# Expert numbers in spare PSUM columns, a later rounding of a residual half, and a reordered start, in a one-core attention, routing and feed-forward kernel

## The chip, the cores and the metric

The kernel runs on one core of one Trainium2 chip. The metric is device time in microseconds. Each core has five engines with queues of their own: TensorE (PE, whose weight loads are listed apart as PEld), VectorE (DVE), ScalarE (ACT), GpSimd (POOL) and SyncE (SP). An engine works through its instructions in program order, and semaphores hold an instruction until others are done.

## The reference

`x` is 64 sequences of 32 tokens with 512 features, all float32. Cut to what matters:

```python
h = einsum('bct,bcd->bdt', x, cond_weights[itok15])         # a 32x32 mix per sequence
# attention: 32 query heads on 8 key/value heads of 16, rotary, causal, softmax
q, k, v = h @ Wq.T, h @ Wk.T, h @ Wv.T
x = x + softmax(rope(q) @ rope(k).T / 4 + causal) @ v @ Wo.T
# routing: two of 8 experts for each token
base   = x @ W.T
logits = x @ Wr.T + 5 * one_hot(itok7)
gates  = softmax over the top 2 of logits, 0 for the others
z      = base + 2 * einsum('bter,bte,eor->bto', x @ A, gates, B)
# feed-forward, linear: bias and a sum of 16 low-rank updates
x = x + z @ F.T + bias + sum_e w_e * (z @ A_e.T) @ Bf_e.T
```

## The kernel before

Every large product is made from float32 operands split into a rounded high part and a low part (`low`, L664, or `subtract`, L297: full value less the rounded one), so that three matmuls give one product (`split_product`, L989). ACT rounds (`..._high`), and DVE or POOL makes the low part (`..._low`).

The 2,048 tokens are 16 tiles of 128 tokens, taken as 8 pairs. A prologue folds the feed-forward into the routing weights (`update_product`, `full_weight`, `full_low`, `fused_product`, `fused_low`), splits the weights (`w2b2_low`, `wo_low`) and prepares pair 0 up to its first two softmaxes. Then `body(k)` runs for k = 0 to 6, and a tail does the rest. Within `body(k)` three pairs are in flight: attention of pair k, mixing, projection and rotary of pair n = k + 1, and the routing and output layers of pair p = k - 1. The order is written out by hand on each engine; all of it is a sequence of calls, in `body` and in the prologue that follows it.

A pair has four attention units u (two per tile). A unit goes PE `scores`, DVE `add_mask` (L696) and `row_max` (L702), POOL `shift` (L302), ACT `exps` (L506), DVE `row_sums` (L706) and `row_inverses` (L710), POOL `normalise` (L307), PE `probs_T` (L1079), ACT `probs_T_copy` (L502), PE `values` (L1094). The rotary of a pair is three rounds j: DVE `rope` (L687, L690), POOL `rope_sum` (L317), ACT `k_high` (L477) or `q_high` (L483), POOL `k_low` or `q_low` (L297), and the key blocks `k_blocks_high` (L492) and `k_blocks_low` (L336).

A residual pair is summed in two halves by DVE (`add_residual`, L720), rounded by ACT (`x1_high`, L516) and its low part is made by POOL (`x1_low`, L297); `output_layers` of the next body reads both. Before, ACT's last instruction of `body(k)` is `x1_high(k, 1)` and POOL's last is `x1_low(k, 1)`.

The routing of a tile: `choose_experts` finds the two best logits (L760 to L762), ACT `gate_exp` makes the exponential and turns their indices into floats (`idxf`, L523), then DVE's `weigh_experts` compares `iota` (0 to 7, a slice of `const` in SBUF) with each index (`first` L768, `second` L769), makes the two weights (`gs` L770, L771) and joins them into `gates` (L772). `gate_hidden` (L780) multiplies them into the hidden part that stands in PSUM, PE transposes that (`transpose_gated`, L1144), ACT and DVE split it, and PE adds the experts' output (`add_experts`, L1152 and L1154).

In PSUM, `b_out0` and `b_out1` are banks of 512 columns; a tile's output layers use columns 0 to 323 of each, and the transposed hidden part columns 324 to 451 of `b_out0`. `b_mix` holds the mixed tokens, `b_o` is the second half of `b_po`. `output_banks` is `b_out` for all tiles but the first tile of the last two pairs.

## Time and profile before

| | us |
|---|---|
| median of 3 runs | 325.29 |
| lowest and highest run | 322.62, 325.41 |
| the profiled execution | 322.29 |
| its span, first to last instruction | 320.6 |
| PE busy in it | 291.3 |
| DVE, POOL, ACT busy in it | 225.8, 182.7, 131.7 |

The profiled execution lies 1.7 us outside its span and 3.0 us below the median of the runs. Engines overlap, so their busy times do not add up; what counts is which wait ends last where PE, the busiest, stands still.

### The profile page before, as it was taken

Reading aid. Unit: us, or ns where it says so; the run is one execution under the profiler, and the core shown is the slowest. Engines: PE = TensorE matmul, PEld = TensorE weight load, DVE = VectorE, ACT = ScalarE, POOL = GpSimd, SP = SyncE. Lnnn points to the kernel's source line nnn. Section 1 sums busy time; section 2 is a strip of 40 time slices with the busy share of each in tenths; the row PEclk is TensorE's granted clock in tenths of the full one; section 3 lists DMA queues with packets and bytes.
Section 4 is the critical chain, followed back from the end, with each engine's and each line's share of the span. In section 5 each row is a group of like instructions: output and inputs, shape, how many; then the busy total and the mean of one; then the engine's idle time right before and its main releaser. Section 6 shows DMA issues by size and latency. Waiting matters only on the chain.

```text
span 320.6 us, 6366 instructions
## 1 busy us (share of the span) xinstructions
PE 291.3 (91%) x2274; PEld 274.2 (86%) x2274; DVE 225.8 (70%) x487; ACT 131.7 (41%) x287; POOL 182.7 (57%) x175
## 2 busy tenths in 40 slices
PE   7896899789969999799979997999979996999995
PEld 6486789688969999799979997999979995988895
DVE  1699567575776687786887688586878687668453
ACT  1566364534641426324642345224642363233320
POOL 4038688949671839373864569174846567375010
PEclk9999999999997999999999999799999999999999
DMA  7951540023102140213112220104011200202001
GB/s 253 407 188 20 141 141 2 11 23 102 35 18 24 42 153 4 31 35 130 44 22 46 99 71 16 18 35 164 7 26 42 67 34 19 49 2 97 34 35 65
DMA packets 33649, 22.06 MB, mean 69 GB/s; under 512 B 21586, under 2 KB 27858, under 8 KB 33234
## 3 DMA queue, kind: packets, MB, share of 16 engines
q1 hardware_dynamic: 31954, 16.11, 17.9%
q10 hardware_dynamic: 1536, 5.53, 4.3%
q8 instruction: 18, 0.29, 0.4%
q14 instruction: 13, 0.11, 0.1%
q0 software_dynamic: 128, 0.02, 0.0%
HBM read 16.40 MB, written 5.24 MB: 68 GB/s over the span
## 4 chain that ended last, share of the span: by engine, by line
DVE 34%; PE 34%; POOL 16%; ACT 6%; issue 6%; DMA 2%; ACTq 1%; DVEq 0%; POOLq 0%
PE b_qkv L993 10%; PE b_s L993 8%; POOL wqkv_raw L302 6%; DVE rope_sin L690 5%; PE b_po L1094 5%; PE b_out L993 5%; DVE rowmax L702 4%; POOL q_sum L317 4%; DVE second L769 3%; DVE gates L772 3%; DVE wqkv_raw L696 3%; DVE rowsum L706 3%; DVE rope_cos L687 3%; ACT wqkv_raw L506 2%; POOL Kbd_lo L336 2%
## 5 line engine op out<-in xcount | busy, mean ns | idle before, releaser
L302 POOL TENSOR_TENSOR wqkv_raw<-wqkv_raw,rowmax 128x512 f32<-128x512 f32 x32 | 33.7, 1052 | 70.6 <-DVE rowmax L702 70.5
L993 PE MATMUL b_qkv<-hT_hi,wqkv_hi 128*128 128x256 f32 x192 | 54.5, 284 | 0.0
L993 PE MATMUL b_qkv<-hT_hi,wqkv_lo 128*128 128x256 f32 x192 | 53.9, 281 | 0.0
L993 PE MATMUL b_qkv<-hT_lo,wqkv_hi 128*128 128x256 f32 x192 | 53.9, 281 | 0.0
L506 ACT ACTIVATE wqkv_raw<-wqkv_raw 128x512 f32<-128x512 f32 x32 | 20.1, 630 | 69.5 <-POOL wqkv_raw L302 69.5
L307 POOL TENSOR_TENSOR wqkv_raw<-wqkv_raw,rowinv 128x512 f32<-128x512 f32 x32 | 33.7, 1054 | 13.6 <-DVE rowinv L710 13.6
L993 PEld LDWEIGHTS b_qkv<-hT_hi,wqkv_hi 128*128 128x128 f32 x192 | 36.2, 189 | 0.8 <-DVE hT_lo L664 0.5
L993 PEld LDWEIGHTS b_qkv<-hT_lo,wqkv_hi 128*128 128x128 f32 x192 | 36.2, 189 | 0.2 <-issue 0.2
L993 PEld LDWEIGHTS b_qkv<-hT_hi,wqkv_lo 128*128 128x128 f32 x192 | 36.2, 189 | 0.0
L336 POOL TENSOR_TENSOR Kbd_lo<-kT_lo,const 128x512 fp32r<-128x512 f32 x32 | 34.2, 1076 | 0.5
L696 DVE TENSOR_TENSOR wqkv_raw<-b_s,const 128x512 f32<-128x512 f32 x32 | 22.1, 689 | 14.7 <-PE b_s L993 14.2
L993 PE MATMUL b_qkv<-oT_hi,wo_hi 128*128 128x256 f32 x112 | 31.6, 282 | 0.0
L993 PE MATMUL b_qkv<-oT_lo,wo_hi 128*128 128x256 f32 x112 | 31.4, 280 | 0.0
L993 PE MATMUL b_qkv<-oT_hi,wo_lo 128*128 128x256 f32 x112 | 31.4, 280 | 0.0
L690 DVE TENSOR_TENSOR rope_sin<-b_qkv,const 64x512 f32<-64x512 f32 (+1 forms) x48 | 28.8, 600 | 1.5
L492 ACT ACTIVATE Kbd_hi<-kT_hi,const 128x256 fp32r<-128x256 f32 x64 | 27.2, 496 | 0.2
L706 DVE TENSOR_REDUCE rowsum<-wqkv_raw 128x16 f32<-128x512 f32 x32 | 21.8, 682 | 7.2 <-ACT wqkv_raw L506 6.9
L993 PE MATMUL b_out<-fw_hi,wfull_lo 128*128 128x324 f32 x112 | 26.8, 313 | 0.0
L993 PE MATMUL b_out<-fw_hi,wfull_hi 128*128 128x324 f32 x112 | 26.4, 313 | 0.0
L702 DVE TENSOR_REDUCE rowmax<-wqkv_raw 128x16 f32<-128x512 f32 x32 | 21.9, 684 | 0.9
L317 POOL TENSOR_TENSOR q_sum<-rope_cos,rope_sin 128x512 f32<-128x512 f32 x16 | 20.6, 1285 | 3.0 <-DVE rope_sin L690 2.0
L297 POOL TENSOR_TENSOR QT_lo<-q_sum,QT_hi 128x512 fp32r<-128x512 f32 x16 | 21.0, 1314 | 0.7 <-ACT QT_hi L483 0.7
(181 smaller groups left out, 795.0 us busy)
## 6 DMA issues: line engine op xcount, KB each, us to landing
xt<-x_dram SPq DMA_DIRECT2D x16, 256.0 KB, 3.6
wfull<-xT_dram SPq DMA_DIRECT2D x8, 512.0 KB, 3.4
out_dram<-afbf_sb SPq DMA_DIRECT2D x16, 256.0 KB, 2.1
wqkv_raw<-wqkv_dram ACTq DMA_DIRECT2D x4, 384.0 KB, 6.5
w2b_raw<-w2b_dram ACTq DMA_DIRECT2D x1, 1280.0 KB, 11.2
afbf_sb<-afbf_dram ACTq DMA_DIRECT2D x1, 1024.0 KB, 5.4
...
```

The lines of the kernel that those rows point to most:

```text
L297: nc.gpsimd.tensor_tensor(dst, full, high.bitcast(F32), ALU.subtract).then_inc(signal, 1)
L302: nc.gpsimd.tensor_tensor(att[:, u % 2], att[:, u % 2], m, ALU.subtract).then_inc(sm["shifted"], 1)
L307: nc.gpsimd.tensor_tensor(att[:, u % 2], att[:, u % 2], r, ALU.mult).then_inc(sm["normed"], 1)
L317: nc.gpsimd.tensor_tensor(dst[:, :], rope_cos[:, 0:width], rope_sin[:, 0:width], ALU.add).then_inc(sm["roped"], 1)
L336: nc.gpsimd.tensor_tensor(Kbd_lo[:, t, heads, :], kT_lo[:, t, :].unsqueeze(1).broadcast_to(shape), group[:, heads].unsqueeze(2).broadcast_ ...
L492: last = nc.scalar.activation(Kbd_hi[:, :, g, :], kT_hi[:, :, :].bitcast(F32), ACT.Identity, scale=group[:, g:g + 1])
L506: nc.scalar.activation(att[:, u % 2], att[:, u % 2], ACT.Exp, scale=float(HD) ** -0.5).then_inc(sm["expd"], 1)
L690: nc.vector.tensor_tensor(spread(rope_sin)[to], src[of], sin[to].unsqueeze(1).broadcast_to([P // 2, runs, S]), ALU.mult).then_inc(sm["rope ...
L696: nc.vector.tensor_tensor(att[:, u % 2], b_s[:, :].rearrange("p (g k) -> p g k", k=S), mask.unsqueeze(1).broadcast_to([P, 2 * HKV, S]), AL ...
L702: nc.vector.tensor_reduce(rowmax[:, u % 2, :], att[:, u % 2], AX.X, ALU.max).then_inc(sm["maxed"], 1)
L706: nc.vector.tensor_reduce(rowsum[:, u % 2, :], att[:, u % 2], AX.X, ALU.add).then_inc(sm["summed"], 1)
L993: last = nc.tensor.matmul(dst, a, b, start=(first and c == 0 and n == 0), stop=(final and c == len(chunks) - 1 and n == 2))
```

## The change

Three groups of edits.

1. The numbers 0 to 7 are copied once into 8 spare columns of `b_out0` (`place_numbers`). For tiles whose output is in `b_out`, `weigh_experts` reads them there instead of from SBUF, and writes `second` to 8 further columns beside them.
2. For k > 0, `x1_high(k, 1)` and `x1_low(k, 1)` move out of `body(k)` into `body(k + 1)`: on ACT behind `o_high(k, 0)`, on POOL behind `shift(k, 2)`. In the same body POOL's `rope_sum(n, 1)` goes ahead of `k_blocks_low(n, 0, 0)`.
3. The prologue and `body(0)` are reordered on all engines: the second mixing goes to `b_o` and no longer waits for the first; all update products and all of `full_weight` and `full_low` come earlier; the `w2b2` load is two DMAs; the low parts of `w2b2` and `wo` are shared two and two between POOL and DVE; `fused_product(1)` goes ahead of the first scores; keys and values of pair 1 are projected in the prologue; in `body(0)` the last query projection is cut in halves around `scores(0, 3)`.

The diff (one context line at each edit, indentation cut, the list of semaphore names left out):

```diff
@@ -18 @@
+NUMBERS = HALF + P
@@ -138 @@
 b_out = [b_out0, b_out1]
+numbers = b_out0[:, NUMBERS:NUMBERS + E2]
+second_beside = b_out0[:, NUMBERS + E2:NUMBERS + 2 * E2]
 b_q = [b_qkv[:, 0:512], b_qkv[:, 512:1024]]
     return (b_q[0][:, 0:2 * P], b_q[1], b_q[0])[j]
+def mix_bank(n, t):
+    return b_o if (n, t) == (0, 1) else b_mix
 def product_banks(p):
@@ -265 @@
     spread_v(0, 1)
-    sp.wait_ge(sm["w2b2_l"], 1)
-    sp.wait_ge(sm["w2b2_l_dve"], C - 1)
+    sp.wait_ge(sm["w2b2_l"], 2)
+    sp.wait_ge(sm["w2b2_l_dve"], 2)
     sp.dma_start(wo_raw, wo).then_inc(sm["wo_in"], 16)
@@ -360 @@
             k_low(n)
-            shift(k, 2)
             k_blocks_low(n, 0, 0)
             rope_sum(n, 1)
+            shift(k, 2)
+            k_blocks_low(n, 0, 1)
+            shift(k, 3)
             normalise(k, 2)
-            shift(k, 3)
             q_low(n, 1)
             rope_sum(n, 2)
-            k_blocks_low(n, 0, 1)
             q_low(n, 2)
             shift(k, 2)
+            x1_low(k - 1, 1)
             normalise(k, 2)
             k_low(n)
+            rope_sum(n, 1)
             k_blocks_low(n, 0, 0)
-            rope_sum(n, 1)
             normalise(k, 3)
@@ -394 @@
             x1_low(k, 0)
-        x1_low(k, 1)
+    w2b2_low(0)
+    w2b2_low(1)
     rope_sum(0, 0)
-    w2b2_low(0)
     k_low(0)
+    k_blocks_low(0, 0, 0)
     rope_sum(0, 1)
-    k_blocks_low(0, 0, 0)
     q_low(0, 1)
@@ -409 @@
     k_blocks_low(0, 1, 0)
+    k_blocks_low(0, 1, 1)
     shift(0, 1)
     normalise(0, 1)
-    k_blocks_low(0, 1, 1)
-    for c in range(C):
-        wo_low(c)
+    wo_low(0)
+    wo_low(1)
     for k in range(PAIRS - 1):
     q = PAIRS - 1
+    x1_low(q - 1, 1)
     shift(q, 2)
@@ -441 @@
         act.dma_start(wfull[:, :, :], wf).then_inc(sm["wf_in"], 16)
-        act.dma_start(w2b2_raw[:, :, :], w2b2).then_inc(sm["w2_in"], 16)
+        act.dma_start(w2b2_raw[:, 0:2, :], w2b2[:, 0:2, :]).then_inc(sm["w2_in"], 16)
+        act.dma_start(w2b2_raw[:, 2:4, :], w2b2[:, 2:4, :]).then_inc(sm["w2_rest"], 16)
     def load_rest():
@@ -453 @@
     def w2b2_high(c):
-        if c == 0:
-            act.wait_ge(sm["w2_in"], 16)
+        act.wait_ge(sm["w2_in" if c < 2 else "w2_rest"], 16)
         nc.scalar.copy(w2b2_hi[:, c, :], w2b2_raw[:, c, :]).then_inc(sm["w2b2_h"], 1)
         act.wait_ge(sm["mixed"], 2 * n + t + 1)
-        nc.scalar.copy(hT_hi[:, :, t], b_mix[:, :].rearrange("p (c n) -> p c n", c=C)).then_inc(sm["hT_h"], 1)
+        nc.scalar.copy(hT_hi[:, :, t], mix_bank(n, t)[:, :].rearrange("p (c n) -> p c n", c=C)).then_inc(sm["hT_h"], 1)
     def value_high(n):
@@ -556 @@
             mix_high(n, 1)
-        if k > 0:
             o_high(k, 0)
+            x1_high(p, 1)
         if k == 0:
-            value_high(n)
+            k_high(n)
             o_high(k, 0)
-            k_high(n)
+            q_high(n, 1)
             exps(k, 2)
+            k_blocks_high(n, 0)
+            exps(k, 3)
         else:
             k_high(n)
-        k_blocks_high(n, 0)
         if k == 0:
-            q_high(n, 1)
-            exps(k, 3)
             k_blocks_high(n, 1)
         else:
+            k_blocks_high(n, 0)
             exps(k, 3)
@@ -582 @@
         probs_T_copy(k, 2)
-        q_high(n, 2)
-        probs_T_copy(k, 3)
+        if k == 0:
+            probs_T_copy(k, 3)
+            q_high(n, 2)
+            mix_high(n + 1, 0)
+            o_high(k, 1)
+        else:
+            q_high(n, 2)
+            probs_T_copy(k, 3)
         if pair(p):
             gh_high(p, 0)
-        if pair(n + 1):
-            mix_high(n + 1, 0)
-        o_high(k, 1)
+        if k > 0:
+            if pair(n + 1):
+                mix_high(n + 1, 0)
+            o_high(k, 1)
         if k == 0:
@@ -597 @@
             gate_exp(p, 1)
-        x1_high(k, 1)
     wqkv_high(0)
@@ -610 @@
     full_high(1)
+    w2b2_high(0)
+    full_high(2)
+    w2b2_high(1)
     value_high(0)
-    full_high(2)
-    w2b2_high(0)
+    full_high(3)
+    w2b2_high(2)
     k_high(0)
-    w2b2_high(1)
-    w2b2_high(2)
     w2b2_high(3)
     q_high(0, 1)
-    full_high(3)
     value_copy(0)
     k_blocks_high(0, 1)
+    fused_high(0)
     q_high(0, 2)
     mix_high(1, 1)
-    fused_high(0)
+    fused_high(1)
     router_high()
     exps(0, 0)
-    fused_high(1)
+    fused_high(2)
     exps(0, 1)
-    fused_high(2)
     wo_high()
     fused_high(3)
+    value_high(1)
     for k in range(PAIRS - 1):
     probs_T_copy(q, 1)
+    x1_high(p, 1)
     gate_exp(p - 1, 1)
@@ -665 @@
         dve.wait_ge(sm["hT_h"], 2 * n + t + 1)
-        low(hT_lo[:, :, t], b_mix[:, :].rearrange("p (c n) -> p c n", c=C), hT_hi[:, :, t], sm["hT_l"])
+        low(hT_lo[:, :, t], mix_bank(n, t)[:, :].rearrange("p (c n) -> p c n", c=C), hT_hi[:, :, t], sm["hT_l"])
     def rope(n, j):
@@ -752 @@
         dve.wait_ge(sm["biased"], 3)
+    def place_numbers():
+        dve.wait_ge(sm["fused_l"], C)
+        nc.vector.tensor_copy(numbers, iota).then_inc(sm["biased"], 1)
+        dve.wait_ge(sm["biased"], 4)
     def choose_experts(p, t):
@@ -765 @@
         dve.wait_ge(sm["gate_exp"], 2 * (2 * p + t) + 2)
-        count(nc.vector.tensor_scalar(first[:, :], iota, idxf[:, 0:1], None, ALU.is_equal))
-        count(nc.vector.tensor_scalar(second[:, :], iota, idxf[:, 1:2], None, ALU.is_equal))
+        own_bank = output_banks(p, t) is b_out
+        choices, other = (numbers, second_beside) if own_bank else (iota, second[:, :])
+        count(nc.vector.tensor_scalar(first[:, :], choices, idxf[:, 0:1], None, ALU.is_equal))
+        count(nc.vector.tensor_scalar(other, choices, idxf[:, 1:2], None, ALU.is_equal))
         step(nc.vector.tensor_scalar(gs[:, 2:3], gs[:, 1:2], 1.0 / SCALING, 1.0 / SCALING, ALU.mult, ALU.add))
         count(nc.vector.reciprocal(gs[:, 3:4], gs[:, 2:3]))
-        count(nc.vector.scalar_tensor_tensor(out=gates[:, :], in0=second[:, :], scalar=gs[:, 1:2],
+        count(nc.vector.scalar_tensor_tensor(out=gates[:, :], in0=other, scalar=gs[:, 1:2],
                                              in1=first[:, :], op0=ALU.mult, op1=ALU.add))
@@ -835 @@
         low(w2b2_lo[:, c, :], w2b2_raw[:, c, :], w2b2_hi[:, c, :], sm["w2b2_l_dve"])
+    def wo_low(c):
+        dve.wait_ge(sm["wo_h"], c + 1)
+        low(wo_lo[:, c, :], wo_raw[:, c, :], wo_hi[:, c, :], sm["wo_l_dve"])
     def wqkv_low(c):
@@ -846 @@
             mix_low(n, 1)
-        else:
-            rope(n, 0)
+        if k == 0:
+            rope(n, 1)
         add_mask(k, 2)
         if k == 0:
-            rope(n, 1)
+            add_mask(k, 3)
+            row_max(k, 3)
         row_sums(k, 2)
             rope(n, 0)
-        add_mask(k, 3)
-        row_max(k, 3)
-        if k == 0:
+            add_mask(k, 3)
+            row_max(k, 3)
+            rope(n, 1)
+        else:
             rope(n, 2)
-        else:
-            rope(n, 1)
         row_sums(k, 3)
@@ -908 @@
     mix_low(0, 1)
-    language_biases()
     full_weight(0)
     full_low(1)
+    full_weight(3)
+    full_low(2)
     rope(0, 0)
-    full_low(2)
+    full_low(3)
     rope(0, 1)
-    full_weight(3)
-    w2b2_low(1)
     w2b2_low(2)
+    rope(0, 2)
     w2b2_low(3)
-    rope(0, 2)
-    full_low(3)
     mix_low(1, 0)
+    add_identity(0)
+    fused_low(0)
     mix_low(1, 1)
-    add_identity(0)
+    add_identity(1)
     add_mask(0, 0)
     row_max(0, 0)
-    fused_low(0)
-    add_identity(1)
+    fused_low(1)
+    add_identity(2)
+    row_sums(0, 0)
+    row_inverses(0, 0)
     add_mask(0, 1)
     row_max(0, 1)
-    fused_low(1)
-    row_sums(0, 0)
-    row_inverses(0, 0)
+    fused_low(2)
+    language_biases()
+    add_identity(3)
     row_sums(0, 1)
     row_inverses(0, 1)
-    add_identity(2)
-    fused_low(2)
-    add_identity(3)
+    wo_low(2)
     fused_low(3)
+    rope(1, 0)
+    place_numbers()
+    wo_low(3)
     for k in range(PAIRS - 1):
@@ -1000 @@
             pe.wait_ge(w_in[t], 64 * (n + 1 - t))
-        if n > 0 or t > 0:
+        if n > 0:
             pe.wait_ge(sm["hT_l"], 2 * n + t)
         for c in range(C):
-            last = nc.tensor.matmul(b_mix[:, P * c:P * c + P], xt[:, t, P * c:P * c + P], wbd[:, t, :],
+            last = nc.tensor.matmul(mix_bank(n, t)[:, P * c:P * c + P], xt[:, t, P * c:P * c + P], wbd[:, t, :],
                                     start=True, stop=True)
@@ -1026 @@
         project(n, b_q[0][:, 2 * P:4 * P], D + P).then_inc(sm["kv_done"], 1)
+    def project_q_part(n, j, half):
+        if half == 0 and j == 2:
+            pe.wait_ge(sm["rope_terms"], 9 * n + 3)
+        elif half == 0 and n > 1:
+            pe.wait_ge(sm["x1_sum"], 2 * (n - 2) + 2)
+        last = project(n, rope_bank(j)[:, 2 * P * half:2 * P * half + 2 * P], P * (2 * (j - 1) + half))
+        if half == 1:
+            last.then_inc(sm["q_done"], 1)
     def project_q(n, j):
-        if j == 2:
-            pe.wait_ge(sm["rope_terms"], 9 * n + 3)
-        elif n > 1:
-            pe.wait_ge(sm["x1_sum"], 2 * (n - 2) + 2)
-        for half in range(2):
-            last = project(n, rope_bank(j)[:, 2 * P * half:2 * P * half + 2 * P], P * (2 * (j - 1) + half))
-        last.then_inc(sm["q_done"], 1)
+        project_q_part(n, j, 0)
+        project_q_part(n, j, 1)
     def transpose_v(n):
@@ -1105 @@
             if p == 0:
-                pe.wait_ge(sm["wo_l"], C)
+                pe.wait_ge(sm["wo_l"], 2)
+                pe.wait_ge(sm["wo_l_dve"], 2)
             pe.wait_ge(sm["oT_l"], 2 * p + 2)
@@ -1173 @@
                 pe.wait_ge(sm["wfull_l"], c + 1)
-                if c == 0:
-                    pe.wait_ge(sm["w2b2_l"], 1)
+                if c < 2:
+                    pe.wait_ge(sm["w2b2_l"], c + 1)
                 else:
-                    pe.wait_ge(sm["w2b2_l_dve"], c)
+                    pe.wait_ge(sm["w2b2_l_dve"], c - 1)
             last = split_product(fused_bank(m)[:, :], [(w2b2_hi[:, c, cols], w2b2_lo[:, c, cols], wfull_hi[:, c, :],
@@ -1191 @@
         if k == 0:
-            project_kv(n)
+            project_q(n, 1)
         elif k > 1:
@@ -1201 @@
         if k == 0:
-            project_q(n, 1)
+            project_q_part(n, 2, 0)
             scores(k, 3)
-            project_q(n, 2)
+            project_q_part(n, 2, 1)
             fused_product(4)
@@ -1216 @@
         probs_T(k, 2)
+        if k == 0:
+            mix(n + 1, 0)
         probs_T(k, 3)
-        if pair(n + 1):
+        if k > 0 and pair(n + 1):
             mix(n + 1, 0)
-        else:
+        elif k > 0:
             output_layers(p, 0, 1)
@@ -1246 @@
     update_product(1)
+    update_product(2)
     mix(0, 1)
-    update_product(2)
+    update_product(3)
     project_kv(0)
     project_q(0, 1)
-    update_product(3)
     project_q(0, 2)
     mix(1, 1)
+    fused_product(1)
     scores(0, 0)
-    fused_product(1)
+    fused_product(2)
     scores(0, 1)
-    fused_product(2)
     fused_product(3)
+    project_kv(1)
     for k in range(PAIRS - 1):
```

## Rows read from the trace of the kernel before

**Rows 1.** The page: busy time of each engine.

```profile
PE 291.3 (91%) x2274; PEld 274.2 (86%) x2274; DVE 225.8 (70%) x487; ACT 131.7 (41%) x287; POOL 182.7 (57%) x175
```

**Rows 2.** Waits of the weight loads, whole span: us in total, times, longest.

```profile
PEld b_out L1144 <- DVE wqkv_raw L780: 14.1, 6, 3.0
PEld b_po L1094 <- ACT wqkv_raw L502: 3.1, 8, 0.5
```

**Rows 3.** Window of the prologue and body 0, stretch, length, PE busy, granted clock, DMA share, GB/s.

```profile
0.00:78.00 78.00, 67.75 (x461) 1.00 0.40 132
```

**Rows 4.** Timeline of PE in body 3: start, us, instruction, idle before and releaser.

```profile
162.93 1.06 PE L1006 MATMUL b_mix<-wbd,xt 128*128 128x128 f32 x8
165.85 0.33 PE L1144 MATMUL b_out<-const,wqkv_raw 128*128 128x128 f32 x1 [1.87 <-DVE wqkv_raw L780]
168.02 0.28 PE L993 MATMUL b_s<-Kbd_hi,QT_hi 128*128 128x256 f32 x1
```

**Rows 5.** Timeline of DVE in body 3, the routing of one tile.

```profile
161.76 0.17 DVE L760 TENSOR_TENSOR logits<-b_out,wqkv_raw 128x8 f32<-128x8 f32 x1
163.11 1.08 DVE L769 TENSOR_SCALAR second<-const,idxf 128x8 f32<-128x8 f32 x1
164.36 1.05 DVE L772 SCALAR_TENSOR_TENSOR gates<-second,gs,first 128x8 f32<-128x8 f32 x1
```

**Rows 6.** By tile: durations in ns (least, median, most) over the whole span.

```profile
L769 DVE TENSOR_SCALAR second<-const,idxf x16: 219/1029/1314, 92.3 to 312.9; 128x8 f32<-128x8 f32 x16
L772 DVE SCALAR_TENSOR_TENSOR gates<-second,gs,first x16: 206/826/1048, 93.6 to 313.3; 128x8 f32<-128x8 f32 x16
L780 DVE SCALAR_TENSOR_TENSOR wqkv_raw<-b_out,gs,gates x14: 350/351/353, 94.7 to 313.7; 128x128 f32<-128x128 f32 x14
```

**Rows 7.** Timeline of POOL and ACT in body 3, beside the routing.

```profile
161.89 1.28 POOL L317 TENSOR_TENSOR q_sum<-rope_cos,rope_sin 128x512 f32<-128x512 f32 x1
163.12 1.04 POOL L336 TENSOR_TENSOR Kbd_lo<-kT_lo,const 128x512 fp32r<-128x512 f32 x1
164.12 1.26 POOL L297 TENSOR_TENSOR QT_lo<-q_sum,QT_hi 128x512 fp32r<-128x512 f32 x1
163.79 0.60 ACT L502 COPY wqkv_raw<-b_s 128x512 f32<-128x512 f32 x1
```

**Rows 8.** Timeline of ACT at the end of body 3 and POOL in body 3: the residual half.

```profile
179.81 0.62 ACT L516 CAST wfull_lo<-afbf_sb 128x512 fp32r<-128x512 f32 x1 [3.21 <-DVE afbf_sb L720]
180.33 0.58 ACT L502 COPY wqkv_raw<-b_po 128x512 f32<-128x512 f32 x1
152.72 1.05 POOL L307 TENSOR_TENSOR wqkv_raw<-wqkv_raw,rowinv 128x512 f32<-128x512 f32 x1 [1.75 <-DVE rowinv L710]
```

**Rows 9.** Window in body 1, columns as in rows 3.

```profile
96.50:97.00 0.50, 0.50 (x4) 0.50 0.28 27
```

**Rows 10.** Chain of work: start, us, what; the same stretch in bodies 1 and 2.

```profile
95.40 1.24 PE b_po L1094 x16
101.06 0.73 PE b_s L993 x6
131.53 1.02 PE b_po L1094 x16
135.70 0.75 PE b_s L993 x6
```

**Rows 11.** Timeline of PE in the prologue.

```profile
21.71 1.88 PE L1163 MATMUL b_po<-afbf_sb 128*128 128x512 f32 x4
32.34 0.50 PE L993 MATMUL b_out<-wfull_hi,w2b_hi 128*128 128x512 f32 x1 [2.73 <-DVE wfull_lo L664]
35.18 0.36 PE L993 MATMUL b_s<-Kbd_hi,QT_hi 128*128 128x256 f32 x1 [0.98 <-POOL QT_lo L297]
```

**Rows 12.** The chain of work from 36 us on, in order of time.

```profile
36.14 2.74 PE b_out L993 x12
66.00 0.97 PE b_s L993 x6
```

2 lines of the change are left out of this document (1 added, 1 removed).

## The prediction, made before the change was run

> **What bounds the kernel now.** I read the page first. PE is busy for 291.3 of 320.6 us, far ahead of DVE and POOL [rows 1], so the time is PE's work plus the stretches in which PE stands still: 29.3 us is the most that reordering can give. The view of waits says where they are. The largest, by far, is the transpose of the gated hidden part: six times, once in each body from 1 to 6, its weight load waits for DVE's L780, 14.1 us in all; the second that repeats is the values' product waiting for ACT's copy [rows 2]. The window of the prologue and body 0 holds another 78.0 - 67.75 = 10.25 us of PE idle [rows 3].
>
> The timeline of body 3 shows one of the six: PE ends the mixing at 163.95 and can transpose only at 165.85 [rows 4]. In that gap DVE works on tiles of 8 columns, and two of these take 1.08 and 1.05 us [rows 5], while L780, on 128 columns, takes 0.35 [rows 6]. By tile, `second` runs from 219 to 1314 ns and `gates` from 206 to 1048, while L780 is 350 to 353 in all 14 [rows 6]. The long ones lie beside POOL's L336 and L297 and end with them: `second` ends at 164.19, in the instant in which the next POOL instruction takes over (164.12), and `gates` ends at 165.41, POOL's at 165.38 [rows 5, 7]. So this is not DVE's work but a wait for POOL. What differs in L780 is that its first operand is in PSUM.
>
> **The gates.** With numbers and `second` in PSUM, `first` and `second` have no SBUF tensor as input and `gates` has one, as L780 has. I take the unblocked durations, 0.22 and 0.21 [rows 6]. In body 3 `second` saves 1.08 - 0.22 = 0.86 and `gates` 1.05 - 0.21 = 0.84: 1.7 us on the chain to PE; what `first` gives besides I leave out. No row shows a `tensor_scalar` with a PSUM input. Its bounds are the undisturbed 0.22 and the present 1.08; L780 and L760 (one operand in PSUM, 0.17, beside a working POOL [rows 5]) are the nearest, so I take the low end.
>
> The rule for this stands in the Trainium skill, SBUF — State Buffer, "Who interferes with whom": DVE contends with GpSimd when two of its inputs are in SBUF or when it runs in a two-port mode, and the loser is blocked for the whole instruction; the trace agrees, 1.05 against 0.35. The skill also has a rule against the change: VectorE: DVE Perf Modes, "The TRN2 errata", charges a PSUM source 62 cycles more than an SBUF one, an estimate of 0.06 us per instruction and 0.2 us for the three; L760's 0.17 does not show it, and the sum goes without it.
>
> What is late next? PE has passed the mixing at 163.95, so at most 165.85 - 163.95 plus the restart is to be had, the weight load's 2.05 of a typical body (14.1 / 6 = 2.35 over all six). Two things can take its place. First, the transposed probabilities of unit 3: ACT copies them behind `q_high(n, 2)`, which follows POOL's `rope_sum(n, 2)`. The move of `rope_sum(n, 1)` ahead of L336 starts it 0.4 earlier, as soon as DVE's terms are there, but POOL idles 0.65 before it, where L336 of 1.04 stood. `rope_sum` ends at 159.1, then L336, `normalise` (1.05 [rows 8]) and `q_low` (1.26) run without a gap to 162.4, where `rope_sum(n, 2)` starts instead of at 161.89, so the copy ends at 164.85 instead of 164.39 [rows 7]. PE would reach unit 3's values at 164.5: a new wait of 0.35. Second, `q_low(n, 2)` ends at 166.0 instead of 165.4 [rows 7], and scores need it at 166.2 instead of 168.02 [rows 4]: 0.2 to spare. I put 0.5 us per body for both, 3.0 for six. Gain: 14.1 - 3.0 = 11.1. Bounds: 0 (nothing unblocked) and 14.1.
>
> **The residual half.** Now ACT rounds it at 179.81 and copies at 180.33, while PE's `probs_T` had ended at 179.3 [rows 8]; the values' weight load waits 3.1 us in all for such copies [rows 2]. With the rounding behind, the copies start when PE delivers, and 16 values calls follow without a gap: about 0.35 for each of six bodies, 2.0 (bounds 0 and 3.1). The rounding goes to an ACT idle of 2.9 us after `o_high`; on POOL, `x1_low` of 1.27 goes to an idle of 1.75 before `normalise` [rows 8], so it ends 0.5 before the inverses arrive. Its reader, `output_layers`, comes at 158.27 and it would end at about 152.2: 6 us of cover. No DMA is issued in any of these moves. Without its cover it would cost up to 1.27 per body.
>
> **The clock.** Right after the wait at the gates in body 1 PE's granted clock is 0.50, 1.2 GHz instead of 2.4 [rows 9], and once more after that wait in body 4. The same stretch of chain takes 101.06 - 95.40 = 5.66 us at the low clock and 135.70 - 131.53 = 4.17 at full [rows 10]: 1.49 each time. With waits of about 0.5 I expect neither: 2 x 1.49 = 3.0 (bounds 0 and 3.0). The other runs' 3 us would be two more of these; that is a guess.
>
> **Prologue and body 0.** Step by step on PE. (a) `update_product(3)` (the row says 1.88 with the last drain, 1.7 from start to next start [rows 11]), between two projections, moves into the wait for the mixing's low part; `transpose_v` comes at 24.6 instead of 26.25. (b) `fused_product(0)` waits 2.73 for the last `full_low` [rows 11], which is last because rotary and three `w2b2_low` stand before it. It now ends at about 22.3; the last of `w2b2_low` ends at about 29. So `fused_product(0)` ends at 29.7 instead of 32.9. (c) `mix(1, 1)`, then `fused_product(1)` of 2.74 [rows 12] covers the wait of 0.98 for `QT_lo` [rows 11]: first scores and `fused_product(1)` are done at 34.4 instead of 38.9. (d) Two fused products, scores and the keys and values (24 matmuls at 0.73 / 6 = 0.12 [rows 10], 2.9) fill PE to 43.5, where the softmax of unit 1 is late: POOL normalises at 43.2 to 44.2. (e) `values(0, 0)` comes at 47.5 instead of 48.77, with 2.9 us of queries done as well: 4.1 ahead. (f) Body 0 is then set by DVE and POOL: POOL's two `wo_low` end at 46.7 and `rope_sum(1, 0)` at 47.8, DVE's `rope(1, 1)` at 49.9, unit 2's mask and maximum at 51.3, unit 3's at 53.3, `rope(1, 2)` at 56.3, unit 3's sums and inverses at 57.3; POOL follows with `normalise` 1.05, `rope_sum` 1.28, ACT's `q_high` 0.6 and `q_low` 1.26 [rows 7, 8], to 61.6. PE has the scores of pair 1 at 61.8 instead of 66.00 [rows 12]. That is 4.2, my value. Bounds: 0, if a chain that I did not move (the `wo` load, softmax of unit 1) holds it; and 10.25 - 2.4 before the first product = 7.8. SP's queue is moved in one place only, its wait before the `wo` load, which is met at 29 as before; the loads behind it keep their times. ACT queues one DMA more at 8.7, where it has nothing else.
>
> **Sum.** 11.1 + 2.0 + 3.0 + 4.2 = 20.3. The profiled execution took 322.3: 302.0. Against the median of 325.3 that is 7.2% less. PE would then idle for about 12 us.
>
> **Rivals.** (A) Waits take the place of those removed: POOL's later `rope_sum(n, 2)` makes both the copy and `q_low` last, with a wait of 1.2 per body instead of 0.5. For it: the spare time is 0.2. Cost 6 x 0.7 = 4.2: 306.2. (B) The start gives nothing, as w2b2's second half, the `wo` load or POOL's mixed queue takes it: 302.0 + 4.2 = 306.2. Against it: three PE waits there have named releasers, and each is moved. (C) The change doesn't do what it says: the DVE instructions still wait for POOL, for example through the indices or weights, which stay in SBUF. Then only boundary and start remain: 322.3 - 2.0 - 4.2 = 316. Against it: L780 reads `gs` and `gates` from SBUF and never waits [rows 6]. (D) Slower: `x1_low` in front of `normalise(k, 2)` makes `output_layers` late. It has 6 us of cover and the gains are 20.3, so it must be 6 + (20.3 + 6.2) / 6 = 10.4 us late in each body for 328.5. I see nothing that does this.
>
> **How the numbers follow.** Forecast 0.6 (its own range 299 to 305), A 0.13, B 0.13, C 0.1, D 0.02, faster than 299 0.02. Range: down to 298.5 (residual waits at the gates of nil, 3.0), up to 309 (A or B and 3 us of clock loss). That leaves out C and D. About 1% is what a measurement of this kernel can tell from no change. All cases but D and a part of C's lower half are faster by over 1%: faster 0.96, same 0.02, slower 0.02.
>
> **What would show it.** In the profile after: `second` and `gates` at 0.2 to 0.25 us in bodies 1 to 6; the transpose's wait for L780 under 0.5 us each, with a wait of values for the copy (L502) in its place; scores of the next pair 2.3 us after the mixing's end instead of 4.1; no window at clock 0.5; a body in 32.5 us instead of 34.65; the first `probs_T` of body 1 at 69 instead of 73.3. The forecast is wrong if `second` stays near 1 us, if body 0 ends where it did, or if PE idles for over 16 us in all.

## The result, and the profile after

The changed kernel takes 309.09 us (median of 4, 308.86 to 309.28) against 323.96 (322.38 to 325.41) before, measured beside it: a ratio of 0.954, interval 0.948 to 0.960. It is faster by 4.6%, and 7 us slower than forecast. The profiled execution took 309.0 us, its span is 306.9. In both kernels single executions differ by how many stretches of PE ran at the low one of its two clocks (1.2 instead of 2.4 GHz): where that matters below, the granted clock stands beside the time, and the ratios leave out executions more than 1.5% above the fastest of their kernel.

The page of the changed kernel: the span, busy time and PE's granted clock in 40 slices, and the shares of the chain that ended last.

```profile
span 306.9 us, 6371 instructions
PE 289.8 (94%) x2274; PEld 272.8 (89%) x2274; DVE 207.0 (67%) x489; ACT 132.3 (43%) x287; POOL 181.7 (59%) x174
...
PEclk9999799999999999999999999999999999999999
...
PE 56%; POOL 21%; DVE 12%; issue 4%; ACT 4%; DMA 2%; DVEq 0%; ACTq 0%; POOLq 0%
```

PE stands still for 17.1 us instead of 29.3 [rows 1]. No slice in the bodies is at a lower clock any more; one in the prologue is. And the chain runs through POOL for 21% of the span (16% before), which will turn out to be the bodies; PE's part of it is 56%, where before PE and DVE had 34% each. The view of waits, PE's own (line waited for, us in total, times, longest):

```profile
PE b_s L1113 <- POOL wqkv_raw L313: 3.9, 5, 1.9
PE b_po L1128 <- ACT wqkv_raw L510: 2.7, 6, 0.6
PE b_out L1023 <- DVE w2b_lo L680: 2.4, 1, 2.4
...
```

The transpose's wait for the gated hidden part [rows 2] is gone from all six bodies. In its place the values' product waits six times for ACT's copy of the transposed probabilities (L510), and in the start there still is a wait of 2.4 us before a fused product, now for `w2b2_low`. By tile, the two DVE instructions that the change is about (least, median and greatest ns, as in [rows 6]):

```profile
L792 DVE TENSOR_SCALAR b_out<-b_out,idxf x14: 223/225/226, 91.8 to 299.3; 128x8 f32<-128x8 f32 x14
L795 DVE SCALAR_TENSOR_TENSOR gates<-b_out,gs,first x14: 205/206/209, 92.2 to 299.7; 128x8 f32<-128x8 f32 x14
```

The first is `second` in its PSUM columns. Neither waits once in 14 times. Body 3 on the timeline, first PE (compare [rows 4]), then POOL [rows 7]:

```profile
157.77 1.06 PE L1036 MATMUL b_mix<-wbd,xt 128*128 128x128 f32 x8
158.66 0.27 PE L1179 MATMUL b_out<-const,wqkv_raw 128*128 128x128 f32 x1
...
159.83 0.66 PE L1128 MATMUL b_po<-wqkv_raw,Vbd 128*64 128x128 f32 x8 [0.30 <-ACT wqkv_raw L510]
...
161.29 0.28 PE L1023 MATMUL b_s<-Kbd_hi,QT_hi 128*128 128x256 f32 x1
```

```profile
152.67 1.30 POOL L323 TENSOR_TENSOR q_sum<-rope_cos,rope_sin 128x512 f32<-128x512 f32 x1 [0.72 <-DVE rope_sin L706]
153.93 1.04 POOL L342 TENSOR_TENSOR Kbd_lo<-kT_lo,const 128x512 fp32r<-128x512 f32 x1
...
157.37 1.27 POOL L323 TENSOR_TENSOR q_sum<-rope_cos,rope_sin 128x512 f32<-128x512 f32 x1
```

PE passes from the mixing straight into the transpose. The scores of the next pair (161.29) come 2.46 us after the mixing's end at 158.83, where 4.1 lay between them before. But PE then waits at 159.83 for a copy that ACT made behind `q_high(n, 2)`, behind the rotary sum that POOL started at 157.37. The chain of work that ended last, through that body (start, length, engine, tile and line):

```profile
146.85 0.72 PE b_s L1023 x6
147.58 2.86 PE b_qkv L1023 x24
150.46 0.69 DVE rope_cos L703
151.18 0.69 DVE rope_sin L706
151.91 0.70 DVE rope_sin L706
152.67 1.30 POOL q_sum L323
153.97 1.00 POOL Kbd_lo L342
154.97 1.01 POOL wqkv_raw L313
155.98 1.25 POOL QT_lo L303
157.37 1.28 POOL q_sum L323
159.83 0.66 PE b_po L1128 x8
...
179.58 0.72 PE b_s L1023 x6
```

From these scores to the same ones of the next body, 179.58 - 146.85 = 32.73 us: a body, where it took 34.65. And for 9 of these 33 us the chain isn't on PE: it leaves at the projections, goes over DVE's rotary terms and five POOL instructions in a row, and comes back at the copy. PE alone doesn't set this body either, though it nearly does. From the scores of one pair to those of the next (length, busy time of PE, PEld, DVE, ACT and POOL, PE's clock, DMA share, GB/s), first in the kernel before, then in the changed one:

```profile
133.37:168.02 34.65, 32.54 (x274) 31.62 (x274) 26.62 (x58) 14.50 (x33) 21.33 (x20) 1.00 0.20 55
128.56:161.29 32.73, 32.43 (x273) 31.55 (x273) 23.31 (x58) 14.80 (x33) 21.29 (x20) 1.00 0.21 59
```

PE's idle time in this body falls from 2.1 us to 0.3.

**By stretches.** Six bodies at 34.65 - 32.73 = 1.92 less are 11.5 us. From the first transposes of body 1 (73.81; before 73.22) to the end there are 233.13 us against 247.38: 14.25 less. The 2.7 that the bodies don't account for I put down to the two low stretches that are gone. Up to body 1 the changed kernel is 0.6 us later, not 4.2 earlier.

### The profile page after: what moved, and what is told of

Same layout as the page of the kernel before. It is cut to its first block, busy times and chain, and to the rows that moved or that the text cites. A ratio compares the mean times of both kernels' runs of the same rounds, so it can differ in the third digit from the quotient of the medians.

```text
span 306.9 us, 6371 instructions
## 1 busy us (share of the span) xinstructions
PE 289.8 (94%) x2274; PEld 272.8 (89%) x2274; DVE 207.0 (67%) x489; ACT 132.3 (43%) x287; POOL 181.7 (59%) x174
## 4 chain that ended last, share of the span: by engine, by line
PE 56%; POOL 21%; DVE 12%; issue 4%; ACT 4%; DMA 2%; DVEq 0%; ACTq 0%; POOLq 0%
PE b_qkv L1023 23%; PE b_out L1023 10%; PE b_s L1023 8%; POOL q_sum L323 6%; DVE rope_sin L706 4%; PE b_po L1128 4%; POOL wqkv_raw L313 4%; POOL QT_lo L303 3%; POOL Kbd_lo L342 3%; PE b_mix L1036 2%; PE b_out L1189 2%; POOL wqkv_raw L308 2%; DVE rope_cos L703 2%; DMA afbf_sb<-afbf_dram 2%; PE b_out L1187 2%
## 5 line engine op out<-in xcount | busy, mean ns | idle before, releaser
L342 POOL TENSOR_TENSOR Kbd_lo<-kT_lo,const 128x512 fp32r<-128x512 f32 x32 | 33.0, 1042 | 0.2
L712 DVE TENSOR_TENSOR wqkv_raw<-b_s,const 128x512 f32<-128x512 f32 x32 | 22.1, 689 | 14.1 <-PE b_s L1023 13.8
L323 POOL TENSOR_TENSOR q_sum<-rope_cos,rope_sin 128x512 f32<-128x512 f32 x16 | 21.8, 1359 | 5.0 <-DVE rope_sin L706 3.9
```

The source lines that it names most:

```text
L323: nc.gpsimd.tensor_tensor(dst[:, :], rope_cos[:, 0:width], rope_sin[:, 0:width], ALU.add).then_inc(sm["roped"], 1)
L342: nc.gpsimd.tensor_tensor(Kbd_lo[:, t, heads, :], kT_lo[:, t, :].unsqueeze(1).broadcast_to(shape), group[:, heads].unsqueeze(2).broadcast_ ...
L712: nc.vector.tensor_tensor(att[:, u % 2], b_s[:, :].rearrange("p (g k) -> p g k", k=S), mask.unsqueeze(1).broadcast_to([P, 2 * HKV, S]), AL ...
```

## The experiments

Four questions were open. What do the gates alone give? Does the residual half give anything? Is the moved `rope_sum(n, 1)` neutral or a loss? Why did the start give nothing? Each kernel below is either the kernel before with a part of the change, or the changed kernel with an edit. All compute everything. They ran on three chips (e1 to e4, e5 to e8, e9 to e12), each beside the kernel before (medians of all its executions there 325.17, 324.83 and 327.02 us, over 13, 7 and 11).

| kernel | what it is | median us (range) | ratio to before (interval) | a body, us | scores of pair 1 at |
|---|---|---|---|---|---|
| e1_gates | before + PSUM columns | 306.13 (305.7-306.6) | 0.945 (0.937-0.953) | 32.45 | 66.11 * |
| e2_residual | before + rounding moved | 318.87 (318.3-321.7) | 0.986 (0.977-0.996) | 34.30 | 66.21 * |
| e3_start | before + new start | 325.5 (323.0-328.7) | 1.002 (0.997-1.008) | | 64.81 |
| e4_bodies | change, old start | 307.73 (307.2-309.7) | 0.950 (0.942-0.958) | 32.73 | 67.83 * |
| e5_rope_back | change, `rope_sum` back | 305.11 (305.1-306.4) | 0.942 (0.934-0.951) | 32.29 | 65.00 |
| e6_gates_residual | e1 and e2 together | 305.89 (305.7-307.1) | 0.945 (0.936-0.953) | 32.30 | 65.94 * |
| e7_biases | change, biases earlier | 307.38 (306.5-308.6) | 0.949 (0.940-0.958) | 32.73 | 64.18 |
| e8_numbers_only | before + numbers alone | 311.41 (310.6-312.3) | 0.960 (0.951-0.968) | 33.23 | 67.12 * |
| e9_start_mended | change, start mended | 306.94 (305.2-307.1) | 0.942 (0.936-0.948) | 32.73 | 64.68 * |
| e10_best | e9 and e5 together | 303.67 (302.8-306.2) | 0.935 (0.928-0.942) | 32.29 | 64.55 * |
| e11_second_only | before + `second` alone | 309.66 (one run) | | 32.73 | 67.49 * |
| e12_changed_again | the changed kernel | 308.06 (307.1-309.2) | 0.947 (0.941-0.953) | 32.73 | 66.78 * |

The body is read from the chain of waits, as above; a star means that the profiled execution had a stretch of low clock in the prologue. The scores of pair 1 came at 66.00 in the kernel before (no star) and at 66.59 in the changed one (star).

**The gates alone.** Only the numbers' columns, filled once behind `fused_low(3)`, and the operands that read them.

```diff
+        numbers = b_out0[:, NUMBERS:NUMBERS + E2]
+        second_beside = b_out0[:, NUMBERS + E2:NUMBERS + 2 * E2]
...
+                choices, other = (numbers, second_beside) if own_bank else (iota, second[:, :])
+                count(nc.vector.tensor_scalar(first[:, :], choices, idxf[:, 0:1], None, ALU.is_equal))
+                count(nc.vector.tensor_scalar(other, choices, idxf[:, 1:2], None, ALU.is_equal))
...
-                count(nc.vector.scalar_tensor_tensor(out=gates[:, :], in0=second[:, :], scalar=gs[:, 1:2],
+                count(nc.vector.scalar_tensor_tensor(out=gates[:, :], in0=other, scalar=gs[:, 1:2],
...
             fused_low(3)
+            place_numbers()
```

> The kernel before with group 1 alone: expert numbers and `second` in spare PSUM columns; every order stays as before. Theory T1 (DVE's two small instructions waited for POOL, and the wait of TensorE behind them is nearly all of the bodies' gain): `second` and `gates` take 0.2 to 0.25 us in every body, the six waits of the transpose for L780 (14.1 us of weight load wait before) fall to nothing, the copy of unit 3 takes their place with at most 0.1 us each because rope_sum(n, 1) is not moved, the window at half clock in body 1 goes. 324 becomes 310 to 312. Rival R1 (the bodies are held by another chain, and the later rounding of the residual half or the earlier rope_sum is what frees them): 318 or more.

306.13 us, 4 below the range expected: by the medians this part alone gives more than the whole change (the intervals of the two ratios overlap; at full clock it is 305.8 against 307.1 to 307.3). A body takes 32.45 us, 2.20 less than before; that is nearly all of the 2.35 per body that the waits for L780 held [rows 2], and no matmul waits for the copy (its weight loads still do, 2.1 us in all). So the mechanism stands, and the 0.5 us per body that I had set aside for what is late next is not a cost of this part.

**The residual half alone.** The moves of `x1_high(p, 1)` on ACT and `x1_low(k - 1, 1)` on POOL, and nothing else.

```diff
                     o_high(k, 0)
+                    x1_high(p, 1)
...
-                x1_high(k, 1)
...
                     shift(k, 2)
+                    x1_low(k - 1, 1)
...
-                x1_low(k, 1)
```

> The kernel before with group 2 alone and without the move of rope_sum: x1_high(k, 1) and x1_low(k, 1) go into the next body. T1: the values' wait for the copy at the start of each body (0.24 us of TensorE, 0.4 of the weight load) goes, six times: 2 us, 322; the wait at the gates stays as it is. R1: 6 us or more, since the critical chain of before runs through add_residual, x1_high and the copy.

318.87 us, and a body of 34.30: 0.35 per body, as priced, while the gates' wait remains (14.1 us, six times). The weight loads' wait for the copies falls from 3.1 us [rows 2] to 0.8. Six times 0.35 are 2.1. By the medians alone, 6.3 apart, this would be rival R1's number, not the 322 expected, so like must be compared with like. At a mean granted clock of 0.989 this kernel took 319.3 and the kernel before, on the same chip, 321.8 and 321.9: 2.5 apart. The spans of two profiled executions are 3.0 apart (317.6, 320.6). The rest of the medians' difference goes with how much low clock the executions had (0.982 to 0.995 here, mostly 0.971 to 0.989 before) and with where it falls. Here one of the two low stretches lies in the prologue, where the old start loses little to it (below), and only one in the bodies, where the kernel before had both [rows 9, 10].

**Both without the moved `rope_sum`.** The two diffs above together.

> The kernel before with groups 1 and 2, rope_sum not moved. T3: as group 1 alone, period 32.45 us, time 305.5 to 306.5; with the gates out of the way DVE reaches add_residual before TensorE's product is there, so the later rounding has only the 0.2 us of the values' wait to win. R3: 307.5 or more.

A body takes 32.30 us: 0.15 less than with the gates alone. The 0.35 and the 2.20 don't add up: with the gates alone changed, only 2.1 us of the waits for the copies are left, and the residual half takes them to 0.8, where it took them from 3.1 in e2_residual. In the whole kernel the residual half is worth 6 x 0.15 = 0.9 by the body, and 305.89 against 306.13 by the medians, which these runs can't tell from nothing.

**The old start with the new bodies.** The same, and `rope_sum(n, 1)` ahead of `k_blocks_low(n, 0, 0)` as in the change.

```diff
                     k_low(n)
+                    rope_sum(n, 1)
                     k_blocks_low(n, 0, 0)
-                    rope_sum(n, 1)
                     normalise(k, 3)
```

> The kernel before with groups 1 and 2 and the rope_sum move, the start as before. T2: the same body period of 32.7 us as the changed kernel, body 1 starting at 73.3 and no half clock in the prologue, so 307.5 to 309.1, not slower than the changed kernel's 309.1. R2: 4 us slower than the changed kernel, 313.

307.73 us with a body of 32.73, the changed kernel's. Against e6_gates_residual, which differs in this line alone, 0.43 us more per body. And in an execution at full clock it takes 307.16, where the changed kernel takes 307.13 to 307.26 (e12_changed_again): the reordered start adds nothing to the whole. In the spans, 305.4 against 305.1 to 305.2, it gives 0.2 to 0.3.

**The `rope_sum` back.** The reverse, in the changed kernel.

```diff
-                    rope_sum(n, 1)
                     k_blocks_low(n, 0, 0)
+                    rope_sum(n, 1)
```

> The changed kernel with one edit undone: in bodies 1 to 6 rope_sum(n, 1) stands behind k_blocks_low(n, 0, 0) again. Theory T3 (the move of rope_sum makes POOL idle 0.7 us in each body and brings the copy of unit 3 0.5 us later, so it costs what the prediction gave as its residual wait): the wait of the values for the copy inside a body goes from 0.3 to 0.6 us to nothing, the body period from 32.73 to 32.45 us, time 307.2 to 307.7. Rival R3 (the 1.6 us between groups 1 alone and all body edits come from the later rounding of the residual half): the period stays at 32.7 and the time at 309.

305.11 us. A body takes 32.29, and POOL in body 3 reads:

```profile
150.01 1.04 POOL L342 TENSOR_TENSOR Kbd_lo<-kT_lo,const 128x512 fp32r<-128x512 f32 x1
151.01 1.29 POOL L323 TENSOR_TENSOR q_sum<-rope_cos,rope_sin 128x512 f32<-128x512 f32 x1
152.26 1.06 POOL L313 TENSOR_TENSOR wqkv_raw<-wqkv_raw,rowinv 128x512 f32<-128x512 f32 x1
153.27 1.29 POOL L303 TENSOR_TENSOR QT_lo<-q_sum,QT_hi 128x512 fp32r<-128x512 f32 x1
154.70 1.28 POOL L323 TENSOR_TENSOR q_sum<-rope_cos,rope_sin 128x512 f32<-128x512 f32 x1
```

The key blocks (1.04) fill POOL's wait for DVE's rotary terms, 0.72 on the timeline of the changed kernel. From one rotary sum's end to the start of the next there are now 154.70 - 152.30 = 2.40 us instead of 157.37 - 153.97 = 3.40. No matmul waits for the copy any more, the chain is on PE for 66% of the span, and from the scores of one pair to those of the next PE doesn't pause:

```profile
126.54:158.83 32.29, 32.29 (x274) 31.64 (x273) 23.32 (x58) 14.52 (x33) 21.33 (x20) 1.00 0.22 59
```

So 32.29 is what PE's own work takes here; what is left to gain in such a body is that work. Two pairs of kernels that differ in this line give the same price: 32.73 - 32.30 and 32.73 - 32.29. Six times 0.43 are 2.6 us; at full clock the times differ by 307.2 - 305.1 = 2.1. That the median lies 2 us below the range expected has another reason: the expectation set out from 309.1, an execution with a stretch of low clock, and three of the four executions here had none.

**Which operand matters.** The numbers in PSUM and `second` still in SBUF, and the other way round.

```diff
+                choices, other = (numbers if own_bank else iota), second[:, :]
```

```diff
+                choices, other = iota, (second_beside if own_bank else second[:, :])
```

> The kernel before with half of group 1: the numbers are read from PSUM, but `second` stays in SBUF, so `gates` has two SBUF inputs as before. If the number of SBUF inputs and the two-port form decide: `first` and `second` take 0.22, `gates` stays at up to 1.05 us beside POOL, and about half of group 1's gain is left: 312 to 316. If any DVE instruction with a small SBUF operand waits for POOL: all stay long, 324.

> The kernel before with the other half of group 1: the numbers stay in SBUF for both comparisons, only `second` is written to PSUM and read there by `gates`. If a tensor_scalar waits for POOL only when input and output are both in SBUF: `second` takes 0.22 us, `gates` 0.21, `first` (SBUF to SBUF) up to 1 us where POOL is at work. If its SBUF input alone makes it wait: `second` or `first` stays at about 1 us each.

By tile, with the numbers alone in PSUM:

```profile
L781 DVE SCALAR_TENSOR_TENSOR gates<-second,gs,first x16: 208/618/1087, 93.5 to 303.2; 128x8 f32<-128x8 f32 x16
...
L778 DVE TENSOR_SCALAR second<-b_out,idxf x14: 215/216/218, 93.2 to 302.8; 128x8 f32<-128x8 f32 x14
```

And with `second` alone in PSUM:

```profile
L778 DVE TENSOR_SCALAR first<-const,idxf x16: 222/387/1148, 93.5 to 300.2; 128x8 f32<-128x8 f32 x16
...
L779 DVE TENSOR_SCALAR b_out<-const,idxf x14: 216/218/224, 94.0 to 300.3; 128x8 f32<-128x8 f32 x14
L782 DVE SCALAR_TENSOR_TENSOR gates<-b_out,gs,first x14: 205/206/208, 94.4 to 300.7; 128x8 f32<-128x8 f32 x14
```

The first two rows show that `second`, whose tensor input is in PSUM, never waits, while `gates` with both tensors in SBUF does. The last three add what I hadn't foreseen: `second` that reads SBUF and only *writes* to PSUM never waits either, while `first`, on the same input and writing to SBUF, does. POOL was at work beside it: in the kernel before, `second` began at 107.47, 0.07 us after POOL's `normalise`, and took 1.03; here it begins at 171.40, again 0.07 after `normalise`, and takes 0.22:

```profile
171.34 1.07 POOL L310 TENSOR_TENSOR wqkv_raw<-wqkv_raw,rowinv 128x512 f32<-128x512 f32 x1
171.40 0.22 DVE L779 TENSOR_SCALAR b_out<-const,idxf 128x8 f32<-128x8 f32 x1
```

Bodies of 33.23 and 32.73 against 34.65 and 32.45: one column set alone gives 1.42 or 1.92 of the 2.20 (the numbers alone took 311.41, where 312 to 316 was expected). They don't add up, and `second` in PSUM by itself is most of it.

**The start alone.** The whole diff without the gates' columns, the residual half and the moved `rope_sum` of the later bodies.

> The changed kernel with groups 1 and 2 and the rope_sum move undone: only the prologue and body 0 are reordered. Theory T2 (the reordered start gives nothing, because the softmax of unit 1 now waits in DVE's queue behind add_identity(3), row_sums(0, 0) and language_biases, and router_low stands ahead of shift(0, 0)): body 1 starts at 73 to 74.5 us as in both kernels so far, time 323 to 326. Rival R2 (the start does gain, and what is lost in the changed kernel comes from its mix with the copied numbers): body 1 starts at 71 or earlier, time 321 or less.

325.5 us, not to be told from the kernel before. Body 1 starts (first transposes) at 72.01, between the 73 to 74.5 of T2 and the 71 of R2; the time is T2's. In its profile, PE at the scores of pair 1:

```profile
64.81 0.36 PE L1010 MATMUL b_s<-Kbd_hi,QT_hi 128*128 128x256 f32 x1 [1.44 <-POOL QT_lo L300]
```

That is 1.2 us ahead of before's 66.00 [rows 12], with PE at full clock all through the prologue, and 3.0 short of the 61.8 that I had worked out. The changed kernel has them at 66.59. PE's granted clock there, in the window 32 to 40 us (length, busy time, matmuls, granted clock, DMA share, GB/s):

```profile
32.00:40.00 8.00, 8.00 (x35) 0.80 0.45 107
```

It falls right after the wait of 2.42 us:

```profile
30.62 0.47 PE L1023 MATMUL b_out<-wfull_hi,w2b_hi 128*128 128x512 f32 x1 [2.42 <-DVE w2b_lo L680]
```

66.59 - 64.81 = 1.8 us is what the low clock costs in the new start (1.6 against e5_rope_back, which has this start and no such stretch). The old one hides a part of it if it is short: with such a stretch its scores of pair 1 come at 65.94 to 66.21 (e1, e2, e6), with a longer one at 67.1 to 67.8 (e4, e8, e11). The one profile without, 66.00, isn't a clean measure of the rest: that execution was late by 0.3 to 0.6 before any clock fell (first fused product after its wait at 32.34, in e1, e2, e4 and e6 at 31.7 to 32.0). By the spans of single executions a short stretch costs the old start 0.5 to 0.9 (e1_gates 304.0 and 304.1 at a clock of 0.998 and 1.00, 304.7 and 304.9 at 0.994; e4_bodies 305.4 at 1.00, 305.9 to 306.3 at 0.992 to 0.994). So by the profiles the new start is 1.2 us ahead of the old one without the low clock, and by the spans of e4_bodies and the changed kernel at full clock only 0.2 to 0.3; with a short stretch it is some 0.4 to 0.6 behind.

**The biases earlier.** In the changed kernel, DVE's three instructions of `language_biases` are ahead of `add_identity(1)`, in an idle of 2.5 us.

```diff
             mix_low(1, 1)
+            language_biases()
             add_identity(1)
...
             fused_low(2)
-            language_biases()
             add_identity(3)
```

> The changed kernel with one edit: language_biases goes from its place ahead of add_identity(3) to a stretch in which DVE idled for 2.5 us and POOL for 4.0 us, ahead of add_identity(1). Theory T4 (the reordered start loses its gain in the softmax of unit 1; language_biases, 2.0 us there, is half of it): its three instructions take 0.7 us, normalise(0, 1) starts at 45.6 instead of 47.5, body 1 starts 1.5 to 2 us earlier, 307.1 to 307.6. Rival R4 (the start is held by another chain, such as POOL's low parts of wo, or the load of wo): body 1 starts within 0.4 us of where it did, 308.7 to 309.3.

307.38 us. At full clock 306.5 and 306.6 against 307.1 to 307.3 of the changed kernel: 0.7 gained, of the 1.5 to 2 that I had expected. Body 1 starts at 71.37, where e5_rope_back, with the changed kernel's start and also at full clock, has 72.22.

**The start mended.** In addition to the biases, `router_high` goes ahead of `fused_high(1)` on ACT, and mask and maximum of unit 1 go ahead of the sums of unit 0 on DVE.

```diff
-            fused_high(1)
             router_high()
+            fused_high(1)
...
-            row_sums(0, 0)
-            row_inverses(0, 0)
             add_mask(0, 1)
             row_max(0, 1)
+            row_sums(0, 0)
+            row_inverses(0, 0)
```

> The changed kernel with three edits to its prologue: language_biases in the idle stretch ahead of add_identity(1), router_high ahead of fused_high(1) so that router_low is done before shift(0, 0), and the mask and maximum of unit 1 ahead of the sums of unit 0. T4 (the softmax of units 0 and 1, queued behind other work on DVE and POOL, is what took the start's gain): normalise(0, 1) starts at 44 or earlier at full clock, body 1 starts at 70 to 70.8 instead of 72.2, time 305.5 to 306. R4 (POOL's work after it holds body 0): body 1 at 71.4 as with the biases alone, time 306.5.

306.94 us; 305.2 and 305.3 at a clock of 0.999, a little better than T4's 305.5. POOL in the prologue of the changed kernel, and then of this one:

```profile
38.38 1.37 POOL L303 TENSOR_TENSOR fw_lo<-a2r_sb,fw_hi 128x544 fp32r<-128x544 f32 x1 [4.00 <-ACT fw_hi L548]
39.71 1.05 POOL L308 TENSOR_TENSOR wqkv_raw<-wqkv_raw,rowmax 128x512 f32<-128x512 f32 x1
...
47.53 1.37 POOL L313 TENSOR_TENSOR wqkv_raw<-wqkv_raw,rowinv 128x512 f32<-128x512 f32 x1 [1.69 <-DVE rowinv L726]
```

```profile
39.16 1.05 POOL L308 TENSOR_TENSOR wqkv_raw<-wqkv_raw,rowmax 128x512 f32<-128x512 f32 x1 [3.23 <-DVE rowmax L718]
...
45.47 1.05 POOL L313 TENSOR_TENSOR wqkv_raw<-wqkv_raw,rowinv 128x512 f32<-128x512 f32 x1 [0.74 <-DVE rowinv L726]
```

Both have the low clock in the prologue, so the 47.53 - 45.47 = 2.1 us by which unit 1 is normalised earlier are the order's. At the scores of pair 1, 66.59 - 64.68 = 1.9 of them are left. Those are 1.9 of the 3.0 that were missing.

**All together, and the changed kernel beside it.** e9_start_mended with `rope_sum(n, 1)` back; and the changed kernel on the same chip.

> The same three edits and rope_sum(n, 1) back behind k_blocks_low(n, 0, 0). The two gains are in different places and add up: rope_sum back gave 305.1 at full clock, the mended start 1 to 2 us: 303.2 to 304.3, faster than the changed kernel by 1.5 %. If the start's gain is given back in body 1: 305.

> The changed kernel itself, beside the next two on one chip. 309.1 where the prologue has its half-clock stretch (mean clock 0.994), and about 307.5 in a run without one (mean clock 1.0), since a window at half clock cost 1.5 us before.

303.67 against 308.06 us on the same chip (at 0.997 to 0.998 and 1.00, 302.9 against 307.2): the two mends add up, 4.3 where they gave 1.9 and 2.1 by themselves, and this kernel is faster than both. Its page:

```profile
PE 288.3 (95%) x2274; PEld 273.0 (90%) x2274; DVE 206.7 (68%) x489; ACT 131.2 (43%) x287; POOL 181.8 (60%) x174
...
PE 68%; POOL 12%; DVE 11%; ACT 3%; issue 3%; DMA 2%; DVEq 0%; ACTq 0%; POOLq 0%
```

PE stands still for 14.1 us, and the chain is on PE for 68% of the span.

## Why the forecast missed

I forecast 302.0 and a range of 298.5 to 309.0; it was 309.09, just outside. The direction held, and the mechanism of the gates. The sum was short by 7 us, in three of its terms, and most of it in one: the start, forecast at 4.2, gave -0.6. The prediction's own signs say the same. Of the three things that were to show it wrong, `second` near 1 us didn't come, but body 0 ended where it did (66.59, before 66.00) and PE idles for over 16 us (17.1).

**The gates: right, and in themselves too low.** `second` and `gates` take 0.225 and 0.206 us, as priced from [rows 6]. "What late is next" was sized at 0.5 us a body, and e1_gates shows 2.35 - 2.20 = 0.15 when nothing else is touched. The copy wait and the late `q_low` that I put under this heading belong to another edit.

**The moved `rope_sum`: the mechanism found, the price put in the wrong column.** The prediction traced the move rightly: POOL would idle 0.65 (0.72 measured) where the key blocks had stood, `rope_sum(n, 2)` would be late, the copy behind it, and PE would wait 0.35 (0.30 in body 3, 2.7 over six). It then treated this as a tax on the gain of the gates and not as an edit with a price of its own. So it never asked what the kernel would be without the move: 0.43 a body better, 2.1 us or more. What I had not seen is that it doesn't stay a wait of one place. The copy's lateness delays the projections of the next pair, from which DVE's terms and POOL's sums follow: the chain closes on itself, and the body runs at that loop's 32.73 and not at PE's own 32.29.

**The residual half: the term too large.** 0.35 a body is right where the gates' wait remains (e2_residual) and 0.15 where it is gone (e6_gates_residual against e1_gates): 0.9 us instead of 2.0. I had taken it from the trace of before, where 3.1 us of waits for the copies stood; the gates' part alone had already brought these down to 2.1. Bodies together: six times 2.20 + 0.15 - 0.43 = 1.92 are 11.5, where 13.1 were forecast (11.1 + 2.0).

**The clock: moved.** The two low stretches in the bodies are gone, as forecast, worth 2.7 of the 3.0. "No window at clock 0.5" failed: in the prologue the wait before `fused_product` stayed, and after it comes such a stretch. I had counted this wait as removed.

**The start: rival B.** It gave -0.6 instead of 4.2, a miss of 4.8, and the steps that failed are these. Step (a) held: transposes of v at 24.82 (24.6). Step (b) failed: I let the last `w2b2_low` end at about 29 and `fused_product(0)` at 29.7, but the last one takes 1.42 us, and one of the same size 0.83:

```profile
24.82 0.83 DVE L680 TENSOR_TENSOR w2b_lo<-w2b_raw,w2b_hi 128x640 fp32r<-128x640 f32 x1
...
29.05 1.42 DVE L680 TENSOR_TENSOR w2b_lo<-w2b_raw,w2b_hi 128x640 fp32r<-128x640 f32 x1
```

The short one began 0.07 us before POOL's next instruction, a rotary sum (24.89), and there that sum took 1.90 us instead of 1.3. The long one began while POOL's key blocks ran (28.75 to 29.79), and the sum behind those took 1.88. So each engine is held in turn, and DVE, which waits for the first of these sums, starts the rotary terms and the last `w2b2_low` later too. The trace of the kernel before had the price:

```profile
24.81 4.72 DVE L664 TENSOR_TENSOR w2b_lo<-w2b_raw,w2b_hi 128x640 fp32r<-128x640 f32 x3
```

That is 1.3 to 1.9 us for each of the three. PE goes on at 30.62. Step (c) failed by that and the clock: `fused_product(1)` took 3.86 us instead of 2.74, and with the first scores it was done at 37.4, not 34.4. Step (d), "POOL normalises at 43.2", was 47.5, and step (e), the first values at 47.5, was 52.4. Two orders were written into the diff that I never walked through: ACT rounds the router's weights behind `fused_high(1)` now, so POOL's `router_low` waits 4.00 for it with `shift(0, 0)` queued behind; and DVE does the sums of unit 0 ahead of unit 1's maximum. Then `language_biases` was moved to where POOL works:

```profile
44.21 0.64 DVE L761 CAST idsf<-ids 128x16 f32<-128x16 int32 x1
44.89 1.09 DVE L763 TENSOR_TENSOR wqkv_raw<-idsf,const 128x128 f32<-128x128 f32 x1
46.01 0.23 DVE L767 TENSOR_SCALAR wqkv_raw<-wqkv_raw 128x128 f32<-128x128 f32 x1
```

Its three instructions last 0.64, 1.09 and 0.23 us here, ahead of unit 1's sums. In e9_start_mended, beside an idle POOL, the middle one takes 0.29; the first takes 1.37 there, beside POOL's `router_low`, so what that kernel gains by the move is that DVE would have idled anyway. In e7_biases, 0.5 us earlier, the two take 0.27 and 0.29. That is the same blocking that the gates part of the change takes away: I had found it in the bodies and did not look for it in what the change moved. Of the 4.8 us, the clock is 1.8 (e3_start against the changed kernel, one profile of each; 1.6 to 2.1 by single times in e12_changed_again), the orders that e9_start_mended mends 1.9, and 1.1 stay unassigned; step (f) is where I would look (in e9_start_mended POOL's two `wo_low` and the first rotary sum take 3.0 and 1.2 us beside DVE's `wo_low`, 2.5 and 0.74 elsewhere), but no run isolates it.

**Other rivals.** C and D didn't come: no instruction of the gates with an operand in PSUM waited, and nothing was late behind `x1_low`. A came in part: the copy's wait, not `q_low`'s, and 0.3 to 0.6 of it instead of 1.2.

**The sum once more.** 302.0, plus 1.6 in the bodies, 0.3 of clock there, 4.8 in the start and 0.4 outside the span (309.0 - 306.9 = 2.1, before 1.7) is 309.1. The range counted A or B and 3 us of clock, not a part of A, all of B and a clock loss in the same kernel. They may not be independent: the low clock began 1.1 us after the end of the wait that stayed in the start (at about 31.8 and at 30.6). But e3_start, e5_rope_back and e7_biases had that wait in their profiles and kept full clock, so that the wait brings it down is not shown.
